# A graph network's first attention in pairs of tiles, its score row kept in memory, an early clear and value-major one-hots

### What does this kernel compute?

```python
x = x + gnn0(layernorm(x), adj)         # first attention
x = x + ffn0(layernorm(x), edge_index)  # mixture of 4 experts, gated by 524288 edges
x = x + gnn1(layernorm(x), adj)         # second attention
x = x + ffn1(layernorm(x))              # mixture of 8 experts

def gnn0(x, adj):
    h = x @ W
    e = leaky_relu((h @ a1)[:, None] + (h @ a2)[None, :], 0.01)
    return elu(softmax(where(adj > 0, e, -1e12), axis=1) @ h)
```

### What was edited?

- project_l0 no longer makes the score row on PE: it transposes the 64 score columns, and writes the row into a memory tensor `srow`. The attention fetches 512 of its values for each block, broadcast over the partitions, on SP's queue.
- attend_leaky works on pairs `v` of tiles (`V` = 32 per block): a turn is eight matmuls into one of two PSUM pairs, a copy or a weigh has 128 x 1024 elements, a multiply is two products. PE multiplies three pairs behind. ACT copies pairs 1, 4 and 6 of eight, DVE the others. ACT's relu is still two instructions.
- The clear of `runs` moves from the phase runs to the phase count: 131 transfers of 384 KB over the whole table.
- The one-hots of the phase count have the edge as their innermost axis; `value` holds each number eight times. `partC` and `offC` lie in a tile of their own, and `plain` is bf16.

```diff
 project_l0
-                    ins = nc.tensor.matmul(PS[:, 4 + g % 2, :], wd[:], XT[:, 4 * g:4 * g + 4, :], start=True, stop=True)
+                pe.wait_ge(scol_ok, 1)
+                nc.tensor.transpose(PS[0:T, 5, 0:P], scol[:], ident[:]).then_inc(s_turned, 1)
...
-                    nc.scalar.copy(srow[:, BANK * g:BANK * g + BANK], PS[:, 4 + g % 2, :]).then_inc(d_out, 1)
+                nc.scalar.copy(srows[:], PS[0:T, 5, 0:P]).then_inc(s_rows, 1)
+                act.wait_ge(s_rows, 1)
+                act.dma_start(srow[0:N, :].rearrange("(t p) o -> t (p o)", p=P), srows[:]).then_inc(s_out, 16)
+                act.dma_start(srow[N:, :].rearrange("(t p) o -> t (p o)", p=P), srows[0:4, :]).then_inc(s_out, 16)
+                act.wait_ge(s_out, 32)
 sort_edges, pack
-        both = recs[:].rearrange("p c k -> p (c k)").bitcast(BF16).rearrange("p (c k) -> p c k", k=6)
-        partC, offC = both[:, 0:CE, 4], both[:, 0:CE, 5]
+        both = ph.sbuf("both", [P, 2, CE], BF16)
+        partC, offC = both[:, 0, :], both[:, 1, :]
+                    link(nc.gpsimd.iota(value[:], pattern=[[1, P], [0, GC]], base=0, channel_multiplier=0,
 sort_edges, count
+                @block.sync
+                def _(sp):
+                    rows = runs.rearrange("(p t) c -> p t c", p=P)
+                    sp.wait_ge(runs_clear, 1)
+                    with sp.Fori(0, LMAX // CHUNK) as i:
+                        sp.dma_start(rows[:, bass.ds(i * CHUNK, CHUNK), :], clear[:]).then_inc(runs_out, 16)
+                    sp.wait_ge(runs_out, 16 * (LMAX // CHUNK))
...
-                            one_hots(nc, OFC[b], OPC[b], iotaF, offC[:, cols], partC[:, cols], NF, GC)[1].then_inc(same_hot, 1)
+                            one_hots_across(nc, OFC[b], OPC[b], value, offC[:, cols], partC[:, cols], NF, GC)[1].then_inc(same_hot, 1)
...
-                                ins = nc.tensor.matmul(HISTC[:, 0:NF], OPC[b][:, c, :], OFC[b][:, c, :], start=False, stop=False, skip_group_check=True)
+                                ins = nc.tensor.matmul(HISTC[:, 0:NF], OPC[b][:, :, c], OFC[b][:, :, c], start=False, stop=False, skip_group_check=True)
...
+def one_hots_across(nc, off_hot, part_hot, value, off, part, NF, GC):
+    return (nc.vector.tensor_tensor(off_hot[:], value[:, 0:NF, :], off.unsqueeze(1).to_broadcast([P, NF, GC]), ALU.is_equal),
+            nc.vector.tensor_tensor(part_hot[:], value[:], part.unsqueeze(1).to_broadcast([P, P, GC]), ALU.is_equal))
 gate_nodes
-                    with sp.Fori(pairs, LMAX // (2 * CK)) as i:
-                        sp.dma_start(nv[:, bass.ds(i * (2 * CK), 2 * CK), :], zeros[:]).then_inc(fill_out, 16)
-                    sp.wait_ge(fill_out, filled)
 attend_leaky
+    ON_ACT = (1, 4, 6)
+        TP = [ph.psum(f"tp{b}", [P, 2, R]) for b in range(2)]
 attend_leaky, PE
+                    x = copier((v - 2) % V)
+                    pe.wait_ge(copied[x], q * PER_BLOCK[x] + (copies(v - 2)[x] if v >= 2 else copies(V + v - 2)[x] - PER_BLOCK[x]) + 1)
 attend_leaky, DVE
+                    copy(q, 0)
+                    for v in range(V):
+                        if v + 1 < V and copier(v + 1) == 1:
+                            copy(q, v + 1)
+                        weigh(q, v)
+                        if v == PROJECT + 3:
+                            finish(step, e, bass.ds(i * RT, RT))
```

More of the change, by code:

```diff
@@ L494, in _ @@
                     step(nc.vector.tensor_scalar(iota[:], iota[:], cnt[:], float(TRASH), ALU.is_ge, ALU.mult))
-                    step(nc.vector.tensor_scalar(plain[:], half[:, :, 1], -16384.0, None, ALU.add))
-                    step(nc.vector.tensor_tensor(dstF[:, 0:CE], plain[:], iota[:], ALU.max))
+                    step(nc.vector.tensor_scalar(same[:], half[:, :, 1], -16384.0, None, ALU.add))
+                    step(nc.vector.tensor_tensor(dstF[:, 0:CE], same[:], iota[:], ALU.max))
                     step(nc.vector.memset(dstF[:, CE:CE + GC], float(TRASH)))
@@ L551, in sort_edges, with _ @@
             same_hot, same_counted, same_ok = pc.sems("same_hot", "same_counted", "same_ok")
+            runs_clear, runs_out = pc.sems("runs_clear", "runs_out")
+            clear = pc.sbuf("clear", [P, CHUNK, runs.shape[1]])
             HC = CE // 2
             with nc.Block() as block:
+                @block.gpsimd
+                def _(pool):
+                    nc.gpsimd.memset(clear[:], 0.0).then_inc(runs_clear, 1)
+                @block.sync
[5 more added lines that the diff above has]
+                    sp.wait_ge(runs_out, 16 * (LMAX // CHUNK))
                 @block.vector
@@ L1184, in attend_leaky, with copies, copier @@
     LAG = 3
+    PROJECT = 4
     NBUF = 4
     NAT = 2
-    TURN_BACK = 6
-    assert C % NBUF == 0 and T % 2 == 0
+    V = T // 2
+    VC = JB // 2
+    ON_ACT = (1, 4, 6)
+    assert C % NBUF == 0 and V % 8 == 0
+    def copies(v):
+        act = (v + 1) // 8 * len(ON_ACT) + sum(k <= v % 8 for k in ON_ACT) if (v + 1) % 8 else (v + 1) // 8 * len(ON_ACT)
+        return act, v + 1 - act
+    def copier(v):
+        return 0 if v % 8 in ON_ACT else 1
+    PER_BLOCK = copies(V - 1)
     with Phase(nc, "at0") as ph:
@@ L1197, in attend_leaky @@
         ev = ph.sbuf("ev", [P, T])
+        qs = ph.sbuf("qs", [P, R])
         qraw = ph.sbuf("qraw", [P, R])
@@ L1208, in attend_leaky @@
         identS = ph.sbuf("identS", [P, P], BF16)
-        TP = [ph.psum(f"tp{b}", [P, R]) for b in range(NBUF)]
+        TP = [ph.psum(f"tp{b}", [P, 2, R]) for b in range(2)]
         OUT = ph.psum("out", [P, R])
@@ L1423, in body @@
                 def body(l, i, q, e):
-                    for u in range(T + LAG):
-                        if u < T:
-                            room(q, u)
-                        if u >= LAG:
-                            multiply(q, e, u - LAG)
+                    for v in range(V + LAG):
+                        if v < V:
+                            room(q, v)
+                        if v >= LAG:
+                            multiply(q, e, v - LAG)
                         else:
                             pe.sem_inc(passed, 1)
-                        if u < T:
-                            turn(u)
-                        if u == TURN_BACK:
+                        if v < V:
+                            turn(v)
+                        if v == PROJECT:
                             project(e)
```

185 lines of the change are left out of this document (95 added, 90 removed).

### What did one profiled run look like?

The page is one execution under the profiler, slowest core; times in us unless marked ns, Lnnn a source line. Parts: engine busy times, 40 slices in busy tenths (PEclk is TensorE's granted clock), DMA queues, the critical chain, the costliest instruction groups (busy, mean ns, idle before and its releaser), DMA issues. The chain is left out here.

```text
span 6124.6 us, 70264 instructions
## 1 busy us (share of the span) xinstructions
PE 3980.3 (65%) x20835; PEld 2388.5 (39%) x20835; DVE 3161.4 (52%) x6562; ACT 1620.0 (26%) x2620; POOL 889.4 (15%) x923
## 2 busy tenths in 40 slices
PE   0003495588888888882200005993999958999999
PEld 0002384344444444441200003662555536666666
DVE  8999986566666666667233103126121263444443
ACT  0000042166666666662000001221000002222222
POOL 0000120277600000000477370000000000000000
PEclk9999987799999999996555557995999977999999
DMA  1000001165655555551111810000333320000000
GB/s 55 0 0 0 0 0 70 56 223 209 219 203 221 203 221 204 222 206 41 16 21 21 316 13 10 0 1 14 98 99 99 99 58 2 4 5 3 5 3 5
DMA packets 212486, 497.29 MB, mean 81 GB/s; under 512 B 66003, under 2 KB 93707, under 8 KB 211468
## 3 DMA queue, kind: packets, MB, share of 16 engines
q1 hardware_dynamic: 154716, 417.18, 19.7%
q10 hardware_dynamic: 29808, 71.57, 3.0%
q0 software_dynamic: 27840, 7.35, 1.3%
HBM read 361.26 MB, written 134.74 MB: 81 GB/s over the span
## 5 line engine op out<-in xcount | busy, mean ns | idle before, releaser
L1414 PE MATMUL at_out<-at_pt,g_H 128*128 128x512 f32 x2048 | 1201.1, 671 | 215.6 <-DVE at_pt L1351 215.6
L1266 ACT ACTIVATE at_rl<-at_qrow,at_less,at_steep 128x512 f32<-128x512 f32 x1024 | 829.8, 813 | 515.6 <-DVE at_pt L1351 515.6
L1626 PE MATMUL at_out<-at_parts,at_a 128*128 128x387 bf16 x4096 | 679.4, 329 | 63.6 <-issue 63.6
L1351 DVE SCALAR_TENSOR_TENSOR at_pt<-at_rl,at_turned 128x512 f32<-128x512 f32 x1024 | 660.8, 684 | 5.3 <-DVE top_X L1338 3.1
L1345 DVE CAST at_turned<-at_tp 128x512 uint8<-128x512 f32 x512 | 353.8, 691 | 546.2 <-PE at_tp L1407 479.8
L1407 PEld LDWEIGHTS at_tp<-at_identS,at_adj 128*128 128x128 fp8e4 x4096 | 327.2, 102 | 631.1 <-issue 631.1
L1626 PEld LDWEIGHTS at_out<-at_parts,at_a 128*128 128x128 fp8e4 x4096 | 399.5, 98 | 343.1 <-issue 66.4
L1928 DVE TENSOR_TENSOR ex_HH<-ex_SL,ex_hp 128x512 f32<-128x512 f32 (+1 forms) x384 | 263.5, 686 | 405.1 <-ACT ex_SL L1920 405.1
L1414 PEld LDWEIGHTS at_out<-at_pt,g_H 128*128 128x128 f32 x2048 | 330.1, 202 | 314.5 <-DVE at_pt L1351 311.6
L1920 ACT ACTIVATE ex_SL<-ex_hp 128x512 f32<-128x512 f32 (+1 forms) x384 | 228.7, 596 | 750.6 <-PE ex_hp L1873 750.6
L1407 PE MATMUL at_tp<-at_identS,at_adj 128*128 128x128 bf16 x4096 | 406.8, 225 | 12.1 <-DVEq L1322 12.1
(11 more groups left out here) (504 smaller groups left out, 4616.5 us busy)
## 6 DMA issues: line engine op xcount, KB each, us to landing
at_adj<-in_adj_dram SPq DMA_DIRECT2D x512, 512.0 KB, 4.8
adjT<-at_turned ACTq DMA_DIRECT2D x128, 512.0 KB
at_a<-adjT SPq DMA_DIRECT2D x128, 512.0 KB, 3.6
runs<-runs_zeros SPq DMA_DIRECT2D x120, 384.0 KB, 3.5
plan<-sort_recs SPq DMA_DIRECT2D x1, 6168.0 KB, 16.0
runs_GT<-tab,runs_RC POOLq DMA_INDIRECT x352, 2.4
rec<-at_part POOLq DMA_INDIRECT x304
runs<-runs_RN ACTq DMA_DIRECT2D x22, 192.0 KB, 2.0
```

The costliest lines, as they stand in the source:

```text
L1266: nc.scalar.activation(RL[u % NBUF][:], qrow[:], ACT.Relu, bias=less[:], scale=steep[:, u:u + 1]).then_inc(relud, 1)
L1351: nc.vector.scalar_tensor_tensor(out=PT[u % NBUF][:], in0=RL[u % NBUF][:], scalar=1.0, in1=AT[u // JB % NAT][:, u % JB, :], op0=ALU.add, o ...
L1414: nc.tensor.matmul(OUT[:], H[:, u, :], PT[u % NBUF][:], start=(u == 0), stop=(u == T - 1)).then_inc(mult, 1)
L1626: ins = nc.tensor.matmul(OUT[:, g, x, 0:3 * D1], ones[c % NBUF][:, j, x * P:(x + 1) * P], parts[:, u].rearrange("p k d -> p (k d)"), start ...
```

### How fast was the old version?

| | us |
|---|---|
| median of 3 runs (6106.77 to 6116.88) | 6109.43 |
| the profiled execution | 6126.31 |
| its span in the trace | 6124.6 |
| PE busy | 3980.3 (65%) |
| DVE busy | 3161.4 (52%) |
| ACT busy | 1620.0 (26%) |
| POOL busy | 889.4 (15%) |

### What did the forecast say?

DVE bounds count, a PE-DVE loop the attention, the clears phase runs. Savings 154 + 4 + 14 + 120 + 72 = 364 from 6126.3 give 5762 profiled, less 17: 5745 us; own range 5690 to 5800, wider 5650 to 5870.

### Did it help?

The kernel now needs 5.9% less time.

The changed kernel takes **5748.55 us** (median of 4 runs, 5747.64 to 5749.14) against 6108.14 before (4 runs, 6106.77 to 6116.88): a ratio of 0.9407, 95% interval 0.9394 to 0.9419. The forecast was 5745, so the number is right within 4 us. Two of its terms are not: they miss by 41 and by 52 us, in opposite directions. The profiled execution took 5749.06; its span is 5747.5, 377.1 less than before, where the terms sum to 364. The medians differ by only 359.6. The profiled execution of before lay 17 above its median and that of after lay at its own; the forecast took these 17 off, which hides the 13 that the terms fell short.

What follows compares the result with a forecast made beforehand.

Steps and rivals of the forecast that it cites:

- the bolder reading: project_l0: without the wide product PE's clock stays at 0.50, for -4 us; -19 if the clock rises as before.
- VectorE's rate: Count stage: faster DVE steps, taken halfway between no gain and half the time, 0.94 us per group, -120 us.
- At twice the price the loads take 0.90 and still fit: Count stage: PE's eight loads at a 16-byte step, 0.45 us now, would stay within DVE's 0.94 per group.
- The objection drawn from the Trainium skill: Count stage: 16-byte steps put each element in its own line, slowing reads; at a factor of four, no gain.
- my row of four-byte steps: Count stage: codes read at every fourth byte load in 102 ns against 98 adjacent, so that step is free.
- Each 7 us at the lower clock cost [...] 3.3 after: First attention: two 7 us half-rate spells per block, each costing 2.8 us before and 3.3 after the change.
- the covered DMA: First attention: a chunk's transfers need 272 GB/s where full is 372, so they stay covered, three chunks ahead.
- (1): Count stage gives nothing back: PE loads take four times as long or DVE gains no rate; 5865 us, chance 0.14.
- (2): Clear not hidden: beside DVE's faster count stage its writes run at half rate, 270 us; 5865 us, chance 0.02.
- (3): Attention bound by DMA: only some 210 to 240 GB/s pass, a block stays at 99 us; 5899 us, chance 0.06.
- (4): Attention slower: DVE's copy waits for late chunk stores, at 3.2 us lateness each +410; 6155 us, chance 0.03.
- (5): Attention better: PE is the bound and its clock holds, 16 us a block; 5645 us, chance 0.07.

Runs made afterwards that it cites:

- Run 6: The changed kernel with the clear of the running-sum table put back behind the rounds of phase runs: 5821.26 us.
- Run 4: The changed kernel with four pairs of one-hot buffers in the count stage instead of two: 5723.09 us.
- run 2: The changed kernel with only the 128-value one-hot (PE's weights) value-major, the 64-value one edge-major again: 5752.05 us.
- run 3: The changed kernel with only the 64-value one-hot (moving operand) value-major, the 128-value one edge-major again: 5790.56 us.
- run 5: The changed kernel with its one-hots in two halves of four edges, so PE reads both operands at a step of 8 bytes: 5713.11 us.
- run 7: The changed kernel without VectorE's nine finishing steps in the attention's blocks (the last one's stays), so it computes less: 5704.05 us.
- run 8: The changed kernel with the nine finishing steps of an attention block spread over six turns, all work kept: 5709.96 us.
- run 9: The changed kernel with one-hots in halves of four edges and the finishing steps spread over six turns: 5672.63 us.
- run 10: The kernel of run 9 plus one pair of products nobody reads, computed by PE at each block's start: 5633.98 us.
- run 12: The kernel of run 10 with the product of a pair four pairs behind its turn instead of three: 5552.41 us.

### Why was the prediction right in sum and wrong in two terms?

- **Pack, runs, project_l0**: -14.0, -75.4 and -2.6 for -14, -72 and -4. Run 6 gives the clear's price alone, 72.7. For project_l0 the bolder reading was right: without the wide product the stretch stays at 0.50.
- **Count**, -79.5 for -120. VectorE's rate was right (0.94 us of work in a group), and the clear was covered. The step that failed is "At twice the price the loads take 0.90 and still fit". Its price for the loads was near (0.94), but it priced the loads alone and compared them with VectorE's period as if either could run ahead. The products took 1.17 us a group instead of 0.61; that, 1.04 of building and 0.21 of hand-overs hold a buffer for 2.42, and with two buffers half of it, 1.21, sets the pace. Run 4 shows the loop (25.5 us back), runs 2 and 3 show that the moving operand's step is most of it, run 5 that 8 bytes cost PE almost nothing. The objection drawn from the Trainium skill, SBUF — State Buffer (SBUF "cachelines"), was nearer to the truth than my row of four-byte steps. The trace agrees that a step of 16 bytes is dearer (eight products 1.17 against 0.61 us), though less than twice and not the factor of four that I tried on it; and with two elements in 16 bytes, run 5, they take 0.66. The rate that the Trainium skill, VectorE: DVE Perf Modes (the perf-mode tier table), gives is borne out: 512 elements more cost 0.26 us instead of 0.53.
- **Attention**, -206.5 for -154. The pair (2.40 for 2.41), the finish's stall (2.48 for 2.6) and the covered DMA (share 0.68, no wait for a store) came as forecast. The step that failed is "Each 7 us at the lower clock cost [...] 3.3 after". It carried two such spells over to each block. After the change most blocks have one, and it is 3.4 us long: one pair of products at 3.68 for 1.98, 1.7 us. So the block lost 8.5 us at its edges (85.3 less 32 x 2.40) where 12.3 were forecast: 4.9 less for the clock, 0.1 less for the finish, but 4.3 at the seam where the sum of the forecast left 3.1. The mean block is 3.6 us under its forecast, 58 over sixteen, near the surplus of 52, of which the table's uncertainty may take up to 17. Runs 7 to 10 show that the spell is real and moves: mostly at the finish while that is in one piece, at every seam without it, nowhere with the seam filled.
- **Rivals.** (1) came a third true by its size, the stage gave 79.5 and not nothing, but by the loop and not by its mechanism: eight loads take 0.94 and not 1.8, and VectorE has its faster rate. (2), (3) and (4) did not come. (5), PE bound with its clock up, is what run 12 made of the kernel; its 16 us a block were even too few: 99.0 to 75.6 are 23.4.

The two misses, and the 13 and 17 us of the two profiled executions, cancel by chance. A sum right within 4 us was no proof of its terms.

### What carries over to other kernels?

When an engine gets faster, ask again for every partner in its buffer loop: with two buffers, the loop costs build + use + hand-overs, halved, and "each fits in the other's period" is not enough. If a layout is changed to suit the writer, price its step for both reads of the product, and try half the step before more buffers. And where TensorE idles for some 2 us at the edge of a loop, work that nobody reads may pay (here 38.7 us), as may one more step of lead for the consumer (81.6 us).

### What was not expected of the hardware?

- In TensorE, the moving operand's step of 16 bytes costs more than the weights': eight products of 64 columns take 1.09 against 0.70 us, where adjacent elements take 0.61, a step of 16 bytes in both operands 1.17 and one of 8 bytes in both 0.66.
- The granted clock's fall is not tied to one stall. With the same waits of 0.96 and 2.16 us at the seam it fell at 4 of 15 seams of the changed kernel, which has a fall at the finish some 60 us earlier, and at all 15 of runs 7 and 8, which have none. What decides between the two levels stays open; the runs show only where it fell and what removed it.
- VectorE keeps its faster rate for bf16 compares when the innermost rows have four elements: 684 ns for 1024 elements, the same as with eight.
